# A transformer layer on eight cores: sums of squares by accumulating DMA, transposes by DMA, and an earlier preparation

## The diff under test

The items of the weight preparation are spread differently over the tiles of the first stage, and end one tile earlier. The ternary slices get two halves of `ch` as their staging, and `bl` only the comparison. SyncE's band loads wait for the last item's VectorE part in place of its store, and V's first load is issued between the second and the third band tile. In the last stage two DMA transposes a tile replace 16 TensorE transposes and two copies from PSUM. In each half the squares of group b = 1 in chunks 5 to 13 are summed by GpSimd's DMA into `rs`, the first as a copy, the others accumulating, and VectorE adds `rs` once (`add_room`). Chunks 4 and 6 are halved too. GpSimd's band and context stores move into its loop over steps.

```diff
 def halved_chunk(c):
-    return c in (8, 10, 12, 14)
+    return c in (4, 6, 8, 10, 12, 14)
+def by_dma(g):
+    return g % 2 == 1 and 5 <= g // 2 % 16 <= 13
+def n_dma(g):
+    return sum(by_dma(i) for i in range(g + 1))
+def n_vec(g):
+    return g + 1 - n_dma(g)
...
+    FIRST = (0, 3, 6, 8, 11, 14, 16, 18, 19, 21, 22, 24)
     def items(t):
-        return range(2 * t - 6, 2 * t - 4) if 3 <= t < 15 else ()
+        return range(FIRST[t - 3], FIRST[t - 2]) if 3 <= t < 14 else range(0)
+    def early(t):
+        return items(t)[:1] if len(items(t)) == 3 else range(0)
+    def late(t):
+        return items(t)[len(early(t)):]
+    def ternary(n):
+        return CH[:, n % 2 * 1024:n % 2 * 1024 + 1024]
...
# SyncE, ahead of the body
-        e.wait_ge(g_w[1], 16 * 8)
+        e.wait_ge(v_pr, 24)
         e.wait_ge(s_z, 2)
         e.wait_ge(g_p, 32)
-        for m in range(4):
-            load_band(0, m)
+        load_band(0, 0)
+        load_band(0, 1)
         e.wait_ge(p_v, 16)
         e.wait_ge(g_v[0], 128)
         e.wait_ge(g_v[1], 128)
         load_v(0)
+        load_band(0, 2)
+        load_band(0, 3)
         load_v(1)
...
# SyncE, last stage
-        for t in range(2, NT + 3):
+        def transposed(t, part):
+            o = t % 2 * 2048 + part * 1024
+            e.dma_start_transpose(QB[:, o:o + 1024].rearrange("p (a b) -> p a b", a=8),
+                                  ACB[:, o:o + 1024]).then_inc(c_t2[t % 2], 16)
+        for t in range(NT + 1):
+            if t >= 2:
+                e.wait_ge(v_o, t - 1)
+                store_out(t - 2, 0, D)
             if t < NT:
-                e.wait_ge(v_x1, t - 1)
-                load_again(t)
-            if t >= 4:
-                e.wait_ge(v_o, t - 3)
-                store_out(t - 4, 0, D)
+                e.wait_ge(a_hi2, t + 1)
+                if t >= 2:
+                    e.wait_ge(p_ff, t - 1)
+                transposed(t, 0)
+                e.wait_ge(v_lo2, t + 1)
+                transposed(t, 1)
+            if t + 2 < NT:
+                e.wait_ge(v_x1, t + 1)
+                load_again(t + 2)
...
# TensorE, last stage
         def ffn_tile(t):
-            e.wait_ge(a_tc2, t + 1)
-            e.wait_ge(v_tc2, t + 1)
+            e.wait_ge(c_t2[t % 2], 32 * (t // 2 + 1))
...
         for t in range(NT):
-            if t < NT - 1:
-                transposes(t, v_lo2, a_tc2, v_tc2, p_t2, AVB, t)
             if t + 2 < NT:
                 wo_tile(t + 2)
-            if t == NT - 2:
-                e.wait_ge(v_x1, NT - 1)
-                transposes(NT - 1, v_lo2, a_tc2, v_tc2, p_t2, AVB2, 0)
             ffn_tile(t)
...
# VectorE
+        def add_room(hf):
+            acc = AC[:, 1024:2048]
+            e.wait_ge(g_s, 16 * n_dma(32 * hf + 31))
+            e.wait_ge(v_add, n_vec(32 * hf + 29))
+            e.tensor_tensor(acc, acc, RS[:], ALU.add).then_inc(v_ar, 1)
...
-                add(2 * s + b)
+                if s % 16 == 15 and b == 1:
+                    add_room(s // 16)
+                if not by_dma(2 * s + b):
+                    add(2 * s + b)
...
-                if ls == 6:
+                if ls == 9:
                     split_wk(p + 1)
-                if ls == 22 and p < NPAIR - 2:
+                if ls == 25 and p < NPAIR - 2:
                     split_wq(p + 2)
-            if hf >= 0 and s % 16 in (1, 2, 4, 5, 6):
-                normalize_context(hf, (1, 2, 4, 5, 6).index(s % 16))
+            if hf >= 0 and s % 16 in (1, 2, 4, 5):
+                normalize_context(hf, (1, 2, 4, 5).index(s % 16))
+                if s % 16 == 5:
+                    normalize_context(hf, 4)
...
         for t in range(NT):
-            if t < NT - 1:
-                second_norm(t)
-            if t == NT - 2:
-                second_norm(NT - 1)
+            second_norm(t)
...
-            e.wait_ge(p_t2, t + 1)
-            o = t % 2 * 2048 + 1024
-            bank = AVB2 if t == NT - 1 else AVB
-            e.tensor_copy(out=QB[:, o:o + 1024], in_=bank[:, 1024:2048]).then_inc(v_tc2, 1)
...
# clips of VectorE and ScalarE: when a buffer of the ring is free
-                e.wait_ge(v_add, g - NTB + 1)
+                if by_dma(g - NTB):
+                    e.wait_ge(g_s, 16 * n_dma(g - NTB))
+                else:
+                    e.wait_ge(v_add, n_vec(g - NTB))
...
# GpSimd
-        store_band(0, 3)
-        for p in range(NPAIR):
-            if p >= 1:
-                store_context(2 * p - 1)
-            if p < NPAIR - 1:
-                for i in range(4):
-                    store_band(p + 1, i)
-            store_context(2 * p)
+        def sum_group(g):
+            n = n_dma(g)
+            to = g % NTB * 1024
+            e.wait_ge(a_t, g + 1)
+            if n > 1:
+                e.wait_ge(g_s, 16 * (n - 1))
+            if not by_dma(g - 2):
+                if g >= 32:
+                    e.wait_ge(v_cn, g // 32)
+                e.dma_start(out=RS[:], in_=TB[:, to:to + 1024]).then_inc(g_s, 16)
+            else:
+                e.dma_start(out=RS[:], in_=TB[:, to:to + 1024], accum_op=ALU.add
+                            ).then_inc(g_s, 16)
+        for s in range(NSTEP):
+            p, ls = s // 32, s % 32
+            if s == 2:
+                store_band(0, 3)
+            if by_dma(2 * s + 1):
+                sum_group(2 * s + 1)
+            if ls in (6, 10, 14, 18) and p < NPAIR - 1:
+                store_band(p + 1, (ls - 6) // 4)
+            if ls == 7 and p >= 1:
+                store_context(2 * p - 1)
+            if ls == 23:
+                store_context(2 * p)
         store_context(15)
```

More of the change, by code:

```diff
@@ L228, in build @@
     c_x = [sem(f"c_x{i}") for i in range(3)]
+    c_t2 = [sem("c_t20"), sem("c_t21")]
     c_wv = [sem(f"c_wv{i}") for i in range(NDC)]
@@ L244, in build @@
     g_o = [sem("g_o0"), sem("g_o1")]
+    g_s = sem("g_s")
     p_t = sem("p_t")
@@ L251, in build @@
     p_wo = sem("p_wo")
-    p_t2 = sem("p_t2")
     p_ff = sem("p_ff")
@@ L270, in build @@
     v_add = sem("v_add")
+    v_ar = sem("v_ar")
     v_rc = sem("v_rc")
@@ L283, in build @@
     v_lo2 = sem("v_lo2")
-    v_tc2 = sem("v_tc2")
     v_o = sem("v_o")
@@ L297, in build @@
     a_hi2 = sem("a_hi2")
-    a_tc2 = sem("a_tc2")
     s_z = sem("s_z")
@@ L313, in build @@
     AVB1 = FP[:, 0:1024].bitcast(BF16)
-    AVB2 = SC[0][:, 0:1024].bitcast(BF16)
     AVB = AV[:, 0:1024].bitcast(BF16)
@@ L462, in sync_program @@
                     e.wait_ge(p_f, u_k(p, 3) + 1)
-                    e.wait_ge(g_w[0], 16 * 8)
+                    for k in range(2):
+                        e.wait_ge(g_w[k], 16 * 8)
                 o = (ls - 1) * 1024
@@ L515, in tensor_program, with transposes @@
     def tensor_program(e):
-        def transposes(t, vl, ac, vc, pt, bank, free):
-            e.wait_ge(vl, t + 1)
+        def transposes(t, bank, free):
+            e.wait_ge(v_lo, t + 1)
             if free >= 1:
-                e.wait_ge(ac, free)
-                e.wait_ge(vc, free)
+                e.wait_ge(a_tc, free)
+                e.wait_ge(v_tc, free)
             for part in range(2):
@@ L526, in transposes @@
                                      ACB[:, o:o + 128], IDB[:, 0:128])
-            tr.then_inc(pt, 1)
+            tr.then_inc(p_t, 1)
         def v_part(t, dc):
@@ L546, in v_tile @@
                 if dc == 4 and t + 1 < NT:
-                    transposes(t + 1, v_lo, a_tc, v_tc, p_t, AVB, t + 1)
+                    transposes(t + 1, AVB, t + 1)
                 v_part(t, dc)
@@ L574, in row_sum @@
             if b == 0:
-                e.wait_ge(v_add, 32 * (hf + 1))
+                e.wait_ge(v_add, n_vec(32 * hf + 31))
                 e.wait_ge(v_f, u_s(hf, 0))
@@ L679, in tensor_program @@
             e.matmul(FP[:, 0:256], IDB[:, 0:128], IDB[:, 0:256], start=True, stop=True)
-        transposes(0, v_lo, a_tc, v_tc, p_t, AVB, 0)
+        transposes(0, AVB, 0)
         e.wait_ge(a_tc, 1)
@@ L685, in tensor_program @@
             v_part(0, dc)
-        transposes(1, v_lo, a_tc, v_tc, p_t, AVB1, 0)
+        transposes(1, AVB1, 0)
         e.wait_ge(a_tc, 2)
@@ L695, in tensor_program @@
             if dc == 5:
-                transposes(2, v_lo, a_tc, v_tc, p_t, AVB, 2)
+                transposes(2, AVB, 2)
         for t in range(2, NT):
@@ L828, in tensor_program @@
         wo_tile(1)
-        e.wait_ge(a_ev, 32)
         for t in range(NT):
-            if t < NT - 1:
-                transposes(t, v_lo2, a_tc2, v_tc2, p_t2, AVB, t)
             if t + 2 < NT:
                 wo_tile(t + 2)
-            if t == NT - 2:
-                e.wait_ge(v_x1, NT - 1)
-                transposes(NT - 1, v_lo2, a_tc2, v_tc2, p_t2, AVB2, 0)
             ffn_tile(t)
@@ L1051, in prepare @@
                 if n == 16:
+                    e.wait_ge(g_w[1], 16 * 4)
                     e.wait_ge(v_fs, 3)
-                e.tensor_scalar(out[:, 1024:2048], ws, cc(NTHR), None,
```

(46 more changed lines are left out.)

## The program it belongs to

```python
def attention(iQ):                                  # b=8, s=2048, D=1024, H=16, AD=64
    qkv = (iQ @ Wa.T + ba).reshape(b, s, 3, H, AD)
    q, k, v = (qkv[:, :, i].transpose(0, 2, 1, 3) for i in range(3))
    rp = clip(pos[None, :] - pos[:, None], -16, 16) + 16
    scores = einsum('bhqd,bhkd->bhqk', q, k) + einsum('bhqd,qkd->bhqk', q, rel_emb[rp])
    t = relu(scores / sqrt(AD) + sn_bias)
    t = t * t
    attn = t / (t.sum(-1, keepdims=True) + 1e-8)
    ctx = einsum('bhqk,bhkd->bhqd', attn, v).transpose(0, 2, 1, 3).reshape(b, s, H * AD)
    return ctx @ Wo.T + bo

def ffn(x):
    scale = max(mean(abs(weight)), 1e-5)
    w_ternary = clip(round(weight / scale), -1, 1)
    return x @ (w_ternary * scale).T

x = x + attention(layernorm(x))
x = x + ffn(layernorm(x))
```

## Where the time went without the edit

| | before |
|---|---|
| time, median of 3 | 1767.62 us (1767.21 to 1856.22) |
| the profiled execution's own time | 1771.07 us |
| its span, slowest core | 1769.5 us |
| PE busy over the span | 1690.3 us (96%) |
| DVE busy | 1369.3 us (77%) |
| ACT busy | 1138.0 us (64%) |

### Its profile

One profiled execution on the slowest core, in us unless ns is written; L12 is line 12 of the kernel. 1 busy time (PEld: TensorE's weight loads), 2 busy tenths in 40 slices (PEclk: granted clock), 3 DMA queues, 4 the chain that ended last, 5 costly groups with the idle time before them and its releaser, 6 DMA issues.

```text
span 1769.5 us, 33706 instructions; the slowest of 8 cores (1755.5 to 1769.5 us)
## 1 busy us (share of the span) xinstructions
PE 1690.3 (96%) x11392; PEld 720.3 (41%) x11558; DVE 1369.3 (77%) x1486; ACT 1138.0 (64%) x1192; POOL 127.7 (7%) x138
## 2 busy tenths in 40 slices
PE   6998986999999999999999999999999998999998
PEld 3444442334434433443443344344333233444444
DVE  7666854798989889898988989988898885554544
ACT  3122125888888888888888888888988991111111
POOL 1011101100110010011001001000100000000000
PEclk9999998999999999999999999999999999999999
DMA  7367444111411321231141123113112423133211
GB/s 229 118 184 219 160 146 127 59 47 30 127 49 39 86 79 49 54 100 49 42 109 52 53 62 89 57 36 98 72 32 52 131 66 130 48 130 98 60 60 48
DMA packets 183703, 153.67 MB, mean 87 GB/s; under 512 B 114864, under 2 KB 155952, under 8 KB 183536
## 3 DMA queue, kind: packets, MB, share of 16 engines
q1 hardware_dynamic: 167328, 94.06, 21.2%
q0 software_dynamic: 15488, 56.76, 8.7%
q10 hardware_dynamic: 720, 0.69, 0.1%
HBM read 86.28 MB, written 65.14 MB: 86 GB/s over the span
## 4 chain that ended last, share of the span: by engine, by line
PE 76%; DVE 7%; issue 6%; SPq 4%; DMA 3%; ACT 2%; POOL 0%; DVEq 0%; ACTq 0%; POOLq 0%
PE sc L605 16%; PE av L670 16%; PE fp L556 15%; PE sc L795 9%; PE fp L818 6%; PE sc L533 5%; PE av L659 3%; DVE ac L1113 3%; SPq L414 2%; PE fp L578 2%; SPq L422 2%; DMA wprep<-bl 2%; PE sc L631 1%; PE av L525 1%; ACT tb L1326 1%
## 5 line engine op out<-in xcount | busy, mean ns | idle before, releaser
L1326 ACT ACTIVATE tb<-sc,cst 128x1024 f32<-128x1024 f32 x502 | 532.9, 1112 | 184.2 <-PE sc L605 124.9
L1113 DVE TENSOR_TENSOR ac<-ac,tb 128x1024 f32<-128x1024 f32 x480 | 575.9, 1238 | 68.0 <-ACT tb L1335 66.3
L1335 ACT ACTIVATE tb<-tb 128x1024 f32<-128x1024 f32 x512 | 512.6, 1054 | 5.9
L670 PE MATMUL av<-tb,vb 128*64 128x512 f32 x1600 | 376.1, 602 | 12.1 <-DMA vb<-vdram 11.3
L605 PE MATMUL sc<-qb,kb 64*128 64x512 bf16 (+8 forms) x3792 | 380.6, 337 | 5.0 <-ACT tb L1326 4.8
L556 PE MATMUL fp<-xnt,wh 128*128 128x512 bf16 x1421 | 326.1, 379 | 13.2 <-issue 7.8
L605 PEld LDWEIGHTS sc<-qb,kb 64*128 64x128 bf16 x3792 | 153.8, 94 | 271.2 <-issue 161.4
L556 PEld LDWEIGHTS fp<-xnt,wh 128*128 128x128 bf16 x1536 | 141.2, 97 | 176.9 <-issue 21.8
L670 PEld LDWEIGHTS av<-tb,vb 128*64 128x64 f32 x1600 | 106.8, 137 | 190.5 <-issue 177.6
L1101 DVE TENSOR_TENSOR tl<-tb 128x1024 bf16<-128x1024 f32 x112 | 147.0, 1313 | 38.7 <-ACT tb L1335 38.7
L795 PE MATMUL sc<-xnt,kb 128*128 128x512 bf16 x752 | 168.1, 381 | 5.8 <-DMA kb<-ctxlo 4.9
(11 more groups left out here) (119 smaller groups left out, 1227.9 us busy)
## 6 DMA issues: line engine op xcount, KB each, us to landing
banddram<-pt POOLq DMA_DIRECT2D x32, 1024.0 KB, 4.8
bl<-banddram SPq DMA_DIRECT2D x576, 32.0 KB, 2.3
cl<-banddram SPq DMA_DIRECT2D x576, 2.0 KB, 1.8
tb<-x SPq DMA_DIRECT2D x16, 512.0 KB, 5.6
ws<-wat SPq DMA_DIRECT2D x16, 512.0 KB, 7.5
ws<-wft SPq DMA_DIRECT2D x16, 512.0 KB, 6.8
vb<-vdram SPq DMA_DIRECT2D x8, 1024.0 KB, 6.3
ws<-x SPq DMA_DIRECT2D x16, 512.0 KB, 4.2
```

The lines of the kernel that those rows point to most:

```text
L670: mm = e.matmul(AV[hh * 64:hh * 64 + 64, b * 512:b * 512 + 512], VB[:, vo:vo + 64], TB[:, to:to + 512], start=(c == 0), stop=(c == 15), ti ...
L1113: e.tensor_tensor(acc, acc, tt, ALU.add).then_inc(v_add, 1)
L1326: e.activation(out=TB[:, to:to + 1024], in_=SC[b][:, 0:1024], func=AF.Relu, bias=cc(SNB), scale=1.0).then_inc(a_re[b], 1)
L1335: e.activation(out=TB[:, to:to + 1024], in_=TB[:, to:to + 1024], func=AF.Square).then_inc(a_t, 1)
```

## Timing with the edit

The kernel now needs 7.1% more time.

The changed kernel takes 1895.34 us (median of 4, 1889.24 to 2041.81) against 1767.55 us (1767.21 to 1856.22) in the same comparison: a ratio of 1.071, interval 1.068 to 1.0745. The profiled execution's slowest core has a span of 1893.2 us against 1769.5. The highest time of each kernel comes from an execution in which the cores of a die ran slower; the ratios leave such executions out.

A forecast was written before the change was run, and what follows sets the result against it. TensorE was taken to bound all three places where the change acts. Gains of 11 (halving), 9 (transposes) and 10 us (start of attention) sum to 30 us, so 1737 us, range 1714 to 1796.

The forecast's parts named there:

- The term that failed: Attention body: nine additions a half leave VectorE, are off the path and give nothing.
- the strongest one to the other side: Body: accumulating DMAs wait for each other, 5.5 us against steps of 4.6; about 1803 us; slower by over 2%: 0.23.
- a cycle of 5 us or less: Body, accumulating DMAs: at such a cycle nothing is lost; held somewhat likelier than 5.5 us.
- Two more halved chunks: Attention body: 56 more halved groups take products out of TensorE, saving up to 14 us, 11 counted.
- The start of attention: Start of attention: band loads no longer wait for a store, V is issued two tiles earlier; 10 us.
- The transposes by DMA: Last stage: transposes leave TensorE, 12 us over 14 tiles, less 3 in the tail; 9 us net.

## Afterwards

### Why the prediction was wrong

The forecast was 1737 us, a gain; the kernel takes 1895. **The main cause is the summing by DMA: with it alone taken out, the kernel takes 1770.41 us, so it costs 125 us.** The nine DMAs of a half (a copy and eight that accumulate) wait for one another, since they write into the same buffer. Each takes 5.8 us (nine in 52.1 us), a step of the body only 4.6 to 4.7, and the buffer that a late DMA still reads is wanted by ScalarE's next clip three steps on. TensorE then waits for ScalarE, and runs at the lower clock after the wait.

**The term that failed** is the one that counted nothing: "the nine additions a half that leave VectorE are off the path and give nothing". They were off the path, and their replacement was not. The way it goes wrong had been named as the strongest one to the other side, a cycle over the step and a ring of six buffers running out, and the runs bear it out. With the same DMAs into two buffers in turn, and so no chain from each to the next, the kernel takes 1824 us, 71 less, with the same bytes. With five DMAs a half, 9.2 us apart, it takes 1785.68. With the chain kept but plain copies in place of additions, a cycle is 4.15 us in the half read, 4.4 in the mean of all, and the kernel takes 1804.31 in its one execution. So a cycle of 5 us or less, which had been held likelier, was the misjudgement: too little was left for reading the destination. And that at such a cycle "nothing is lost" does not hold either: with the plain copies 34 us are lost against the kernel without these DMAs. The profile before has plain stores of 512 KB landing in 3.6 us and of 1,024 KB in 4.8, and from them an estimate was to be had: 512 KB more take 1.2 us more, so 512 KB to be read besides give 4.8 us to land, which with any time from a landing to the next issue is over the step. Measured are 4.9 us to land and 0.5 from there to the next issue.

The size was off as well: that branch, at a cycle of 5.5 us, gave 4 us a half and 1803 us, which already lay above the stated range of 1714 to 1796; measured are 7.8 a half at a mean cycle of 5.8. Three things were not counted. First, the last landing is followed by VectorE's addition of the buffer, in order before its last square, and the denominator's product waits for both: on core 4 48.0 us of waits in the changed kernel, 13.8 without DMA sums, 23.9 with five sums where no DMA is late. Second, the same products took 38.9 us more of TensorE's time on that core, at a mean granted clock of 0.971 against 0.993. Third, when the DMA engines carry other loads a cycle is longer: in the last pair of heads the last cycles took 8.8 and 9.8 us beside 15 loads of the last stage's weights, and 8.2 to 10.8 beside the loads of the context and of x. Where no clip waits for a DMA, a residue stays over the kernel without DMA sums, 15 us with five sums and 54 with nine in two buffers. Some of it may be traffic: waits for the band's corner loads, absent without DMA sums, were 7.7 us with five sums and 17.3 with nine in two buffers, and these loads landed in 2.0 and 2.4 us in the median against 1.8. How much of the residue the traffic makes and how much the end of the half was not separated by a run of its own.

The Trainium skill, in "Collectives: The Full Stack", section "The bandwidth ceiling: the fold count and why AG ≠ RS ≠ AR", says of collectives that a ReduceScatter is slower than an AllGather because its add needs two reads of sources and not because of the adding, with a measured ratio of 1.93. This case's trace agrees in the ratio, and shows nothing of its reason: GpSimd's queue took 27.9% of the 16 engines over 1893.2 us with accumulation, 8.5% without any of these DMAs over 1767.2 us and 19.2% over 1802.8 us with plain copies, which makes 2.6 us of all 16 engines for each of the 144 DMAs with accumulation and 1.4 with plain copies. As 16 of the 144 are copies in both, it is 2.8 us for one that accumulates, a ratio of 2.0.

**Two more halved chunks**, counted at 11 us, gave nothing: without DMA sums the kernel takes 1755.96 us with six halved chunks and 1755.09 with four. The products did get shorter, by 7.6 us of TensorE's busy time on one core and not the 14 read from the rows, but each halved group costs VectorE 1.22 us for its low half; VectorE went from 89 to 94% busy, and TensorE's wait for the low half rose from nothing to 10.2 us. The prediction had looked at ScalarE's room, not at VectorE's. Whether they pay with VectorE really relieved was not run.

**The start of attention**, counted as 10 us won by V's earlier load and the shorter wait ahead of the bands, has two opposite effects in it. The gain came nearly as counted: the wait for V, 7.4 to 11.3 us in the kernel before, is gone, and the kernel that keeps of the change only these two, the transposes and GpSimd's stores in its loop begins its body 1.4 us earlier and has a body 7.3 us shorter. But the body of the changed kernel begins 14.5 us later than before: the new spread of the weight preparation, for which the prediction had no term at all, costs 14.5 us (1770.41 against 1755.96 with the old one). A third item in a tile stands in ScalarE's and VectorE's queue ahead of copies that TensorE needs, and waits there for its own load.

**The transposes by DMA**, 12 us less 3 in the tail, held: the stage after the body takes 301.3 us against 310.2 in the kernel that keeps them, 8.9 us won (8.1 in the mean of all eight cores). The last FFN tile waits 5.5 us for its transposes in the changed kernel, where TensorE waited 2.9 us for the last normalization before: 2.6 us more, with 3 foreseen.

Put together from the runs: sums by DMA +125, spread of the preparation +14.5, halving 0, transposes and early V -12 in the time (18 by stage in the profiled executions, 15 in the mean of all eight cores), about +128, against 127.8 measured.

### What to carry to other kernels

Work moved from a busy engine to accumulating DMAs is a chain if all add into one place: compare one cycle, issue to landing with the destination read too, with the time between two operands, and count how long the operand's buffer is held; more than one destination or fewer such DMAs break the chain. Here even that did not pay: with two destinations the kernel stayed 54 us above the one without these DMAs, with five DMAs in place of nine 15 us. What the queue hands back at the end, one more addition before the next stage may start, is on the path even where every single DMA was not. In an in-order queue, filler work that waits for a load must stand behind the work that others wait for.

### What the runs showed of the hardware

An accumulating DMA of 512 KB within SBUF landed in 4.9 us and cycled in 5.8 us in the mean (5.4 in the median) when each waits for the one before; the same as a plain copy landed in 3.2 us and cycled in 4.4 us (4.2). GpSimd's issue of it took 0.85 us, against 0.53 for the plain one. A wait of about 3 us in the body was followed by a granted clock of 0.57 over the next 5 us.

DMA transposes of a 128 by 1024 tile of bf16 landed in 3.2 us, issued back to back by SyncE in 2.6 us for two. In the changed kernel's timeline of the last stage the pair ends before TensorE needs it:

```profile
1704.25 2.60 SPq L527 DMA_TRANSPOSE qb<-ac  x2
1704.70 7.07 PE L858 MATMUL fp<-xnt,qb 128*128 128x512 bf16 x32
...
1711.61 10.52 PE L836 MATMUL sc<-xnt,kb 128*128 128x512 bf16 x48
...
1721.24 2.62 SPq L527 DMA_TRANSPOSE qb<-ac  x2
1721.97 7.07 PE L858 MATMUL fp<-xnt,qb 128*128 128x512 bf16 x32
```

The pair issued at 1704.25 is for the tile after the one whose product starts at 1704.70, and a period is 17.3 us. The Trainium skill, in "Advanced Engine Details and Errata", section "X-Bar Transpose (TRN2)", says that transposing DMAs are as fast as ordinary ones. The rows of this case come near that without reaching it: 3.2 us in the median for 256 KB transposed within SBUF, against 2.0 us for a plain 256 KB store of the result and 3.8 us for a 512 KB load of x in the same stage.
